# Setup of a cross-attention and gated-FFN kernel: positions spread by TensorE, separate banks for the folded queries, squares shared with VectorE, gathers of x after W_o

## The chip, the cores and the metric

The kernel runs on one core of one Trainium2 chip. The metric is the device time of one execution in microseconds (us). Engines are named as in the profile: PE is TensorE, DVE is VectorE, ACT is ScalarE, POOL is GpSimd, SP is SyncE, which here only issues DMAs.

## The reference, cut to what matters

```python
x = x + xattn(layernorm(x), ctx, itok, W_kvc, W_dq, W_uq, W_qr, W_uk, W_kr, W_uv, W_o)
x = x + ffn(layernorm(x), gate_w, gate_b, val_w, val_b, out_w, out_b)

def xattn(q, kv, seg_id, ...):             # 4 batches, 512 queries, 512 keys, 16 heads
    kv_c, q_c = kv @ W_kvc, q @ W_dq       # latents of 128 and 192
    q_nope, q_rope = q_c @ W_uq, rope(q_c @ W_qr)
    k_nope, v, k_rope = kv_c @ W_uk, kv_c @ W_uv, rope(kv_c @ W_kr)
    scores = (q_nope . k_nope + q_rope . k_rope) / sqrt(192)
    good = (k_ids <= seg_id) & (k_ids >= seg_id - 8)      # a window of keys for each query
    return (softmax(where(good, scores, -1e30)) @ v) @ W_o

def ffn(x, ...):                            # bit-linear: x rounded to 8 bits, weights to -1, 0, 1
    return bit_linear(silu(bit_linear(x, gate_w, gate_b)) * bit_linear(x, val_w, val_b), out_w, out_b)
```

`seg_id` is the input `itok`: one position in the keys for each of the 2048 queries. The inputs and the result are float32.

## The kernel before

**Stages.** A setup stage runs once. Then 16 tiles of 128 queries go through attention (`phase1`), and the same 16 tiles through the FFN (`phase2`). The change touches the setup alone.

**What the setup makes.** The queries of each batch are sorted by their position, so that a tile of 128 needs few keys. To sort, every query's key (position times 512 plus its index) is compared with all 512 keys of its batch: VectorE compares one quarter of a batch, ScalarE three (`ranks`). That needs the keys of a batch along the free dimension in all 128 partitions: `key_r`, made from `seg_r`, a copy of `itok` that a DMA broadcasts into every partition. One-hot matrices made of the ranks are then multiplied by TensorE into the sorted order `idx`, and GpSimd gathers x by it, a tile of 256 KB in each `gather_x`.

Beside that, TensorE makes the key latents (`latent_keys`), the rotary keys, the folded queries W_uq W_uk^T of 16 heads in four groups (`query_product(0)` to `(3)`), and the products W_uv W_o of 16 heads (`output_products`). All folded weights are split into a high and a low float16 part: ScalarE writes the high part, VectorE the low part (the helper `low`). The split needs a power-of-two scale for each matrix, which `scales` derives from sums of squares. `square` makes these on ScalarE in pieces of 1024 columns; `totals` adds them over the partitions on TensorE. `scales(0)` serves all but the products, `scales(1)`, which needs the squares of W_o, serves the products.

**Order.** Each engine runs its own list of instructions as it is written, and semaphores join the lists. All loads go out on SP's queue in one written order: `itok` in two forms, W_kvc, the contexts (4 MB) with small constants among them, W_uq, W_uk, W_dq, W_qr, W_uv, W_o (4 MB, semaphore `wo_ld`), biases. The gathers go out on GpSimd's queue.

**PSUM.** `uqk_banks` has two pairs of banks for the four groups of folded queries, so that group g waits until VectorE has read group g-2 (`uqk_ev`). The 64 last rows of a group are needed in both halves of the partitions of `uqk2h`; ScalarE writes them twice.

**The end of the setup** is, in VectorE's list: the low parts of groups 2 and 3, `q_low(0)`, `scales(1)`, the low parts of W_qr (`qr_parts`), then the low parts of the first eight products, then the rotary products of tile 0. In GpSimd's list the gathers stand ahead of `stage_keys(0)`, which waits for `qr_parts`.

Of the kernel before, what the change touches and what calls it, by code (L numbers as in the profile page):

```python
# [26 lines left out]
ALU = mybir.AluOpType  # L27
# [4 lines left out]
F16 = mybir.dt.float16  # L32
# [36 lines left out]
def build(nc, x, ctxT, itok, itokT, cs, cosn, sinn, wkvc, wdq, uqT, ukT, uvT, wo, qr, kr, gate, val, outw,  # L69
# [3 lines left out]
    with ctx:  # L73
# [13 lines left out]
        uqk_banks = ((ps_qa, ps_qb), (ps_s[0], ps_s[1]))  # L87
# [45 lines left out]
        seg_r = xf[:, 0:2048].bitcast(I32)  # L133
# [22 lines left out]
        vo = vof.bitcast(F16).rearrange("p (h s n) -> p h s n", h=H, s=2)  # L156
        ctx_sb = vof.rearrange("p (b k n) -> p b k n", b=BATCH, k=KD)
# [57 lines left out]
        def key_windows(W):  # L215
# [54 lines left out]
        names = """const_ld seg_ld first_ld0 first_ld1 first_ld2 first_ld3 krw_ld ctx_ld1 ctx_ld2 ctx_ld3 kvw_ld uw_ld uv_ld wo_ld x0_ld x_ld qw_ld cs_ld st_ld bias_ld stored  # L270
# [10 lines left out]
            squared sum_step tot_ps scale_step qr_hi qr_parts uqk_hi vo_hi qc_hi ol_hi  # L281
# [8 lines left out]
        def _(sp):  # L290
            sp.dma_start(seg_i[:, :], itokT).then_inc(S["seg_ld"], 16)
            sp.dma_start(seg_r, itok.partition_broadcast(P)).then_inc(S["seg_ld"], 16)
# [13 lines left out]
            sp.dma_start(uqT_sb, uqT.rearrange("(h p) n -> p h n", p=P)).then_inc(S["uw_ld"], 16)  # L306
            sp.dma_start(ukT_sb, ukT.rearrange("(h p) n -> p h n", p=P)).then_inc(S["uw_ld"], 16)
# [62 lines left out]

            sp.wait_ge(S["uqk_ps"], NG)
# [11 lines left out]
        def _(pe):  # L383
# [11 lines left out]

            pe.wait_ge(S["kvw_ld"], 16)
# [19 lines left out]
            def query_product(g):  # L416

                wait(pe, S["uqk_ev"], 2 * (g - 1))
                a, b = uqk_banks[g % 2]
                half = 64 * (g // 2)  # L420
                for j in range(GH):
# [5 lines left out]
                mm.then_inc(S["uqk_ps"], 1)  # L427
# [21 lines left out]
            def totals(n, columns):  # L449

                wait(pe, S["scale_step"], n)
                pe.wait_ge(S["sum_step"], n + 1)
                nc.tensor.matmul(ps_out[:, 0:2 * (columns.stop - columns.start)], ones[:, :], ssum[:, :, columns],
                                 start=True, stop=True).then_inc(S["tot_ps"], 1)

            pe.wait_ge(S["zeros"], 1)
            pe.wait_ge(S["uw_ld"], 32)
# [5 lines left out]
            pe.wait_ge(S["idx_ready"], 1)  # L463
# [23 lines left out]
            def phase1(W):  # L487
# [116 lines left out]
                pe.wait_ge(S["qr_parts"], 1)  # L604
                project(0, 0)
# [108 lines left out]
        def _(act):  # L714
# [20 lines left out]
            def square(src, side, n, columns=None, to=0):  # L735

                for c in columns or range(0, src.shape[1], 1024):
                    w = min(1024, src.shape[1] - c)
                    nc.scalar.activation(psplit[:, :, :].rearrange("p s n -> p (s n)")[:, 0:w], src[:, c:c + w], ACT.Square,  # L739
# [19 lines left out]
            act.wait_ge(S["sort_step"], 4)  # L759
# [19 lines left out]
            for g in range(NG):  # L779
                act.wait_ge(S["uqk_ps"], g + 1)  # L780
                half = 64 * (g // 2)
                a, b = uqk_banks[g % 2]
                nc.scalar.activation(uqk1[:, 0, g * GH:(g + 1) * GH, :], a[:, :].rearrange("p (h n) -> p h n", h=GH),
                                     ACT.Identity, scale=up[:, 1:2])
                for to in (0, 64):
                    ins = nc.scalar.activation(uqk2h[to:to + 64, g * GH:(g + 1) * GH, :],
                                               b[half:half + 64, :].rearrange("p (h n) -> p h n", h=GH),
                                               ACT.Identity, scale=up[half:half + 64, 1:2])
# [985 lines left out]
```

## Time and profile before

| | us |
|---|---|
| median of 3 runs | 743.7 (743.66 to 745.13) |
| profiled execution: its own time | 746.28 |
| profiled execution: span of the trace | 744.5 |
| PE busy in the span | 683.5 (92%) |
| DVE, ACT, POOL busy | 575.0, 508.1, 346.8 |

The profiled execution is 1.78 us longer than its span, and 2.6 us above the median of the runs. A time in a timeline counts from the start of the span; a value in square brackets behind a row is the engine's idle time ahead of it, and what ended that.

### The profile page before, as it was taken

Reading aid. Unit: us, or ns where it says so; the run is one execution under the profiler, and the core shown is the slowest. Engines: PE = TensorE matmul, PEld = TensorE weight load, DVE = VectorE, ACT = ScalarE, POOL = GpSimd, SP = SyncE. Lnnn points to the kernel's source line nnn. Section 1 sums busy time; section 2 is a strip of 40 time slices with the busy share of each in tenths; the row PEclk is TensorE's granted clock in tenths of the full one; section 3 lists DMA queues with packets and bytes.
Section 4 is the critical chain, followed back from the end, with each engine's and each line's share of the span. In section 5 each row is a group of like instructions: output and inputs, shape, how many; then the busy total and the mean of one; then the engine's idle time right before and its main releaser. Section 6 shows DMA issues by size and latency. Waiting matters only on the chain.

```text
span 744.5 us, 17565 instructions
## 1 busy us (share of the span) xinstructions
PE 683.5 (92%) x5800; PEld 420.1 (56%) x5818; DVE 575.0 (77%) x1347; ACT 508.1 (68%) x1177; POOL 346.8 (47%) x568
## 2 busy tenths in 40 slices
PE   5976869999999999899999999999899999999994
PEld 2444356676676676676766776776544444444442
DVE  4644877988888888878878978978768888888862
ACT  3688566666666666667877877877747767667671
POOL 2054155565565555554565565555323343442421
PEclk9955999999999999999999999999999999999998
DMA  9976025434334324324344344343213222232231
GB/s 320 335 264 225 1 37 119 86 94 121 90 85 127 104 65 130 110 56 116 54 130 113 61 123 113 62 122 114 44 29 72 57 70 64 63 85 56 70 64 54
DMA packets 121155, 76.40 MB, mean 103 GB/s; under 512 B 103456, under 2 KB 106656, under 8 KB 120992
## 3 DMA queue, kind: packets, MB, share of 16 engines
q1 hardware_dynamic: 117792, 65.50, 34.4%
q0 software_dynamic: 3328, 10.49, 4.4%
q8 instruction: 15, 0.25, 0.1%
q14 instruction: 20, 0.16, 0.1%
HBM read 47.08 MB, written 4.19 MB: 69 GB/s over the span
## 4 chain that ended last, share of the span: by engine, by line
PE 35%; issue 19%; POOL 17%; ACT 13%; DVE 11%; DMA 3%; POOLq 0%; ACTq 0%; DVEq 0%; SPq 0%
PE bank L653 14%; PE bank L665 6%; POOL tA L1056 4%; POOL pr_all L1087 4%; POOL qrt L1059 3%; PE bank L575 3%; ACT pr_all L878 3%; ACT win L847 2%; PE bank L391 2%; PE bank L484 2%; DVE mx L1486 2%; POOL cs_sb L1030 2%; DVE tB L1453 2%; DVE win L1460 2%; ACT psplit L739 1%
## 5 line engine op out<-in xcount | busy, mean ns | idle before, releaser
L575 PE MATMUL bank<-vo,win 128*128 128x512 f16 x768 | 176.2, 379 | 0.3 <-DVE win L1460 0.2
L878 ACT ACTIVATE pr_all<-bank,nm,factors 128x96 f32<-128x96 f32 x256 | 107.0, 428 | 93.0 <-DVE nm L1489 93.0
L575 PEld LDWEIGHTS bank<-vo,win 128*128 128x128 f16 x768 | 73.1, 98 | 76.6 <-DVE win L1460 0.5
L653 PE MATMUL bank<-tern,xnT 128*128 128x512 bf16 x496 | 112.6, 379 | 2.3 <-issue 2.2
L1056 POOL TENSOR_TENSOR tA<-tA,tB 128x256 f32<-128x256 f32 x64 | 49.9, 780 | 137.8 <-DVE tB L1453 137.8
L1460 DVE TENSOR_TENSOR win<-bank,win 128x512 f16<-128x512 f32 x64 | 44.3, 692 | 58.6 <-ACT win L847 58.6
L1091 POOL TENSOR_TENSOR psplit<-pr_all,psplit 128x384 f16<-128x384 f32 x64 | 58.6, 916 | 49.0 <-ACT psplit L853 49.0
L653 PEld LDWEIGHTS bank<-tern,xnT 128*128 128x128 bf16 x512 | 47.4, 98 | 60.2 <-issue 7.2
L523 PE MATMUL bank<-qcs,projw 128*128 128x128 f16 x768 | 75.7, 220 | 0.0
L1635 DVE SCALAR_TENSOR_TENSOR vo<-bank,small,vo 128x512 f32<-128x512 f32 x64 | 46.6, 749 | 26.5 <-ACT vo L941 15.4
L665 PE MATMUL bank<-tern,vo 128*128 128x512 bf16 x254 | 60.0, 379 | 1.4 <-ACT vo L976 1.0
L1087 POOL TENSOR_TENSOR pr_all<-pr_all,rc 128x384 f32<-128x384 f32 x64 | 52.9, 826 | 11.9 <-DVE rc L1517 11.9
L941 ACT ACTIVATE vo<-bank,small 128x512 f32<-128x512 f32 x64 | 42.1, 681 | 21.2 <-PE bank L653 21.1
L524 PE MATMUL bank<-qcs,projw 128*128 128x128 f16 x256 | 56.4, 220 | 0.0
L525 PE MATMUL bank<-qcs,projw 128*128 128x128 f16 x256 | 56.4, 220 | 0.0
L1453 DVE TENSOR_TENSOR tB<-bank,csT 64x256 f32<-64x256 f32 x128 | 54.0, 422 | 1.7
L564 PE MATMUL bank<-pt_sb,win 96*128 96x512 f16 x192 | 52.0, 379 | 2.6 <-DMA pt_sb<-psplit 2.6
L523 PEld LDWEIGHTS bank<-qcs,projw 128*128 128x128 f16 x768 | 54.3, 99 | 0.0
L853 ACT CAST psplit<-pr_all 128x384 f16<-128x384 f32 x64 | 32.6, 509 | 31.7 <-POOL pr_all L1087 30.8
L550 PE MATMUL bank<-win,ql 128*128 128x96 f16 x768 | 54.0, 207 | 0.0
L947 ACT ACTIVATE vo<-vo,magic,small 128x1024 f32<-128x1024 f32 x30 | 37.1, 1237 | 24.6 <-DVE small L1648 24.6
L553 PE MATMUL bank<-win,qrt 128*128 128x192 f16 x384 | 53.3, 249 | 0.0
(245 smaller groups left out, 1607.7 us busy)
## 6 DMA issues: line engine op xcount, KB each, us to landing
stage<-in_gate SPq DMA_DIRECT2D x16, 512.0 KB, 4.1
stage<-in_val SPq DMA_DIRECT2D x16, 512.0 KB, 4.8
stage<-in_outw SPq DMA_DIRECT2D x16, 512.0 KB, 5.7
tern<-in_wo SPq DMA_DIRECT2D x1, 4096.0 KB, 25.4
vo<-in_ctxT SPq DMA_DIRECT2D x3, 1024.0 KB, 11.4
stage<-in_uqT SPq DMA_DIRECT2D x1, 1536.0 KB, 15.9
x_all<-in_itok SPq DMA_DIRECT2D x1, 1024.0 KB, 5.4
vo<-in_ctxT SPq DMA_DIRECT2D x4, 256.0 KB, 6.8
```

The costliest lines, as they stand in the source:

```text
L523: nc.tensor.matmul(o, uqk1[:, w, h, :], qcs[:, 0, q, :], start=(w + q == 0), stop=False)
L524: nc.tensor.matmul(o, uqk2h[:, h, :], qcs[:, 1, 1, :], start=False, stop=False)
L525: mm = nc.tensor.matmul(o, uqk2l[:, h % 8, :], qcs[:, 1 + h // 8, 0, :], start=False, stop=True)
L575: mm = nc.tensor.matmul(ps_out[:, :], ol[u % 2][:, q, j, :], vo[:, h, w, :], start=(h + w + q == 0), stop=(h == H - 1 and w == 1))
L653: mm = nc.tensor.matmul(ps[half][:, :], xqT[:, k, :], w[:, k, c * 512:(c + 1) * 512], start=False, stop=(k == KD - 1))
L665: mm = nc.tensor.matmul(ps_o[:, :], hqT[:, k, :], tern_o[:, k, :], start=(k == 0), stop=(k == FK - 1))
L878: ins = nc.scalar.activation(pr[u % 2][:, j * KW:(j + 1) * KW], ps_s[u % 2][:, j * KW:(j + 1) * KW], ACT.Exp, scale=sexp, bias=nm[u % 2][: ...
L1056: nc.gpsimd.tensor_tensor(tA[:, :, :], tA[:, :, :], tB[:, :, :], ALU.add).then_inc(S["rope_sum"], 1)
L1087: nc.gpsimd.tensor_tensor(p3, p3, rc[u % 2][:, :].unsqueeze(2).to_broadcast([P, HU, KW]), ALU.mult).then_inc(S["p_ready"], 1)
L1091: nc.gpsimd.tensor_tensor(psplit[:, 1, :].rearrange("p (j k) -> p j k", j=HU)[:, :, 0:KW], p3, psplit[:, 0, :].rearrange("p (j k) -> p j k ...
L1453: ins = nc.vector.tensor_tensor(tB[here, :, :], ps_qb[there, 0:n * P].rearrange("p (j n) -> p j n", j=n), csT[there, 1, :].unsqueeze(1).to ...
L1460: nc.vector.tensor_tensor(ol[r][:, 1, :, :], ps_ol[:, 0:HU * P].rearrange("p (j n) -> p j n", j=HU), ol[r][:, 0, :, :], ALU.subtract).then ...
```

## The change

- SP no longer loads the broadcast copy of `itok` (1 MB). The 8 KB copy is spread by 16 TensorE matmuls (`val_c` broadcast as weights, times the identity) into four banks, and VectorE makes `key_r` from these batch by batch, so that ScalarE's `ranks(b)` wait for one batch.
- Each of the four groups of folded queries has banks of its own; groups no longer wait for `uqk_ev`. TensorE's order of groups, totals and edges is new, and `totals` write to another bank.
- ScalarE squares in pieces of up to 2048 columns. VectorE takes the squares of W_uk (two of 1024) and the last quarter of W_o (2048).
- ScalarE squares W_o in one go between groups 1 and 2, then turns out x, then groups 2 and 3, then W_qr, then `q_out(0)`. VectorE has `scales(1)` and `x_low(0)` ahead of groups 2 and 3, and `q_low(0)` after W_qr.
- ScalarE writes the 64 last rows of a group once; SP copies them to the other half by DMA (`uqk_dup`), for which TensorE waits ahead of `project(0, 0)`.
- GpSimd gathers tile 0 of x, computes `rstd` of tile 0, waits for `wo_ld`, and then gathers tiles 1 to 15.

```diff
-        uqk_banks = ((ps_qa, ps_qb), (ps_s[0], ps_s[1]))
+        uqk_banks = ((ps_qa, ps_qb), (ps_s[0], ps_s[1]), (ps_pt, ps_qb), (ps_out, ps_s[1]))
+        seg_banks = (ps_qb, ps_prep, ps_out, ps_pt)
...
-            sp.dma_start(seg_r, itok.partition_broadcast(P)).then_inc(S["seg_ld"], 16)
...
+            for g in range(NG):
+                sp.wait_ge(S["uqk_hi"], g + 1)
+                here, there = (slice(0, 64), slice(64, P)) if g < 2 else (slice(64, P), slice(0, 64))
+                sp.dma_start(uqk2h[there, g * GH:(g + 1) * GH, :], uqk2h[here, g * GH:(g + 1) * GH, :]).then_inc(S["uqk_dup"], 16)
...
+            pe.wait_ge(S["sort_step"], 1)
+            for b in range(BATCH):
+                for q in range(4):
+                    t = 4 * b + q
+                    mm = nc.tensor.matmul(seg_banks[b][:, q * P:(q + 1) * P], val_c[:, t, 1:2].to_broadcast([P, P]), identh[:, :],
+                                          start=True, stop=True)
+                mm.then_inc(S["seg_ps"], 1)
...
             query_product(0)
-            totals(0, slice(1, 5))
-
-            pe.wait_ge(S["pool_const"], 6)
+            pe.wait_ge(S["kr_mul"], 2 * BATCH)
+            query_product(1, range(0, 1))
             pe.wait_ge(S["seg_ready"], 1)
             pe.wait_ge(S["idx_ready"], 1)
+            totals(0, slice(1, 5))
+            query_product(1, range(1, GH))
...
                 pe.wait_ge(S["qr_parts"], 1)
+                pe.wait_ge(S["uqk_dup"], 16 * NG)
                 project(0, 0)
...
             for b in range(BATCH):
+                act.wait_ge(S["sort_step"], b + 3)
                 ranks(b)
+                if b == BATCH - 1:
+                    act.wait_ge(S["zeros"], 1)
+                    act.wait_ge(S["uq_ld"], 16)
+                    square(stf, 0, 1, (0,))
                 keys_copy(b)
...
-                for to in (0, 64):
-                    ins = nc.scalar.activation(uqk2h[to:to + 64, g * GH:(g + 1) * GH, :],
...
+                nc.scalar.activation(uqk2h[half:half + 64, g * GH:(g + 1) * GH, :],
+                                     b[half:half + 64, :].rearrange("p (h n) -> p h n", h=GH),
+                                     ACT.Identity, scale=up[half:half + 64, 1:2]).then_inc(S["uqk_hi"], 1)
...
             gather_x(0)
             gather_cs(0)
+            inv_std(0, S["veps_done"], S["rstd_ready"])
+            pool.wait_ge(S["wo_ld"], 16)
             for t in range(1, T):
                 if t == T - 2:
                     pool.wait_ge(S["wdq_parts"], 1)
                 gather_x(t)
-                if t == 5:
-                    inv_std(0, S["veps_done"], S["rstd_ready"])
...
+            for b in range(BATCH):
+                dve.wait_ge(S["seg_ps"], b + 1)
+                stepped(nc.vector.scalar_tensor_tensor(out=key_r[:, b * LQ:(b + 1) * LQ], in0=seg_banks[b][:, :], scalar=float(LQ),
+                                                       in1=lrow_i, op0=ALU.mult, op1=ALU.add))
+
+            def square_too(src, side, n, c):
+
+                nc.vector.scalar_tensor_tensor(out=dve_junk[:, 0:src.shape[1]], in0=src, scalar=1.0, in1=src, op0=ALU.mult, op1=ALU.mult,
+                                               accum_out=ssq[:, side, n, c:c + 1]).then_inc(S["squared_too"], 1)
```

The order on ScalarE from the wait for W_o on. In these rows `projw<-bank` is the high part of a group of folded queries (the row of 64 partitions its 64 last rows), `psplit` or `vo` from `tern` is a square of W_o, `xnT` is x turned, `qcs` is `q_out(0)`, and `projw<-win` is W_qr. Before:

```order
L739 ACTIVATE psplit,sums<-tern 128x1024 [waits wo_ld]
L739 ACTIVATE psplit,sums<-tern 128x1024 [waits squared] x2
L783 ACTIVATE projw<-bank4,up 128x512 [waits uqk_ps,squared]
L786 ACTIVATE projw<-bank5,up 64x512 x2
L718 CAST xnT<-bank7 128x512 [waits xt_done]
L739 ACTIVATE psplit,sums<-tern 128x1024
L739 ACTIVATE psplit,sums<-tern 128x1024 [waits squared]
L783 ACTIVATE projw<-bank0,up 128x512 [waits uqk_ps,squared]
L786 ACTIVATE projw<-bank1,up 64x512 x2
L739 ACTIVATE psplit,sums<-tern 128x1024
L739 ACTIVATE psplit,sums<-tern 128x1024 [waits squared] x2
L726 ACTIVATE qcs<-bank7 128x128 [waits qc_done,score_scale,squared]
```

The same place after the change:

```order
L757 ACTIVATE vo,sums<-tern 128x2048 [waits wo_ld]
L757 ACTIVATE vo,sums<-tern 128x2048 [waits squared] x2
L736 CAST xnT<-bank7 128x512 [waits xt_done,squared]
L802 ACTIVATE projw<-bank2,up 128x512 [waits uqk_ps]
L804 ACTIVATE projw<-bank5,up 64x512
L802 ACTIVATE projw<-bank6,up 128x512 [waits uqk_ps]
L804 ACTIVATE projw<-bank1,up 64x512
L814 ACTIVATE projw<-win,up 128x1024
L818 ACTIVATE projw<-win,up 64x512 x4
L744 ACTIVATE qcs<-bank7 128x128 [waits qc_done,score_scale]
```

Eight squares of W_o in three places have become three in one place, groups 2 and 3 read banks of their own (2 and 6) and have one row of 64x512 where they had two, and W_qr, which followed `q_out(0)`, stands ahead of it.

The order on GpSimd from the first gather on. `x_all` is a gather of a tile of x, `cs_sb` the gather of tile 0's rotary factors. Before:

```order
L1021 DMA x_all<-in_x,idx 128x512 [waits idx_ready]
L1027 COPY idx_cs<-idx_b 128x1
L1029 TENSOR_TENSOR carry_p<-mhalf 128x1 [waits cs_idx]
L1030 DMA cs_sb<-in_cs,idx_cs 128x256
L1021 DMA x_all<-in_x,idx 128x512 x5
L1035 TENSOR_TENSOR rstd<-ve,mhalf 128x1 [waits veps_done]
L1021 DMA x_all<-in_x,idx 128x512 x8
L1021 DMA x_all<-in_x,idx 128x512 [waits wdq_parts]
```

After the change:

```order
L1035 DMA x_all<-in_x,idx 128x512 [waits idx_ready]
L1041 COPY idx_cs<-idx_b 128x1
L1043 TENSOR_TENSOR carry_p<-mhalf 128x1 [waits cs_idx]
L1044 DMA cs_sb<-in_cs,idx_cs 128x256
L1049 TENSOR_TENSOR rstd<-ve,mhalf 128x1 [waits veps_done]
L1035 DMA x_all<-in_x,idx 128x512 [waits wo_ld]
L1035 DMA x_all<-in_x,idx 128x512 x12
L1035 DMA x_all<-in_x,idx 128x512 [waits wdq_parts]
```

In both lists one more gather follows, and then the wait of `stage_keys(0)` for `qr_parts`. All fifteen gathers but the first of x now stand behind `rstd` and the wait for W_o; before, five stood ahead of `rstd` and none waited for W_o.

## Rows read from the trace of the kernel before

**Rows 1.** Page: mean busy share of the DMA engines in 40 slices, in tenths

```profile
DMA  9976025434334324324344344343213222232231
```

**Rows 2.** Windows: stretch, busy of PE, PEld, DVE, ACT, POOL (count), clock, DMA share, GB/s

```profile
0.00:9.00 9.00, 0.02 (x1) 0.05 (x1) 3.62 (x18) 1.28 (x1) 5.46 (x26) 1.00 0.77 251
...
38.00:42.00 4.00, 0.00 (x0) 0.00 (x0) 0.17 (x1) 3.87 (x9) 3.23 (x5) 0.80 1.04 388
42.00:50.00 8.00, 7.90 (x26) 5.24 (x26) 4.74 (x24) 6.33 (x10) 3.83 (x4) 0.50 1.01 372
50.00:56.00 6.00, 4.68 (x15) 2.84 (x15) 4.07 (x8) 4.23 (x8) 2.46 (x2) 0.50 0.04 14
```

**Rows 3.** Chain that ended last, in order of time: start, us, what

```profile
8.98 9.13 PE bank L391 x16
...
63.95 1.16 ACT psplit L739 x2
```

**Rows 4.** DMA issues: tile from input, queue, count, KB each, median us to landing

```profile
tern<-in_wo SPq DMA_DIRECT2D x1, 4096.0 KB, 25.4
...
x_all<-in_itok SPq DMA_DIRECT2D x1, 1024.0 KB, 5.4
...
brow<-bsplit SPq DMA_DIRECT2D x24, 2.0 KB, 1.8
```

**Rows 5.** Timeline, ScalarE: start, us, line, op, tiles [idle before, releaser]

```profile
52.53 1.06 ACT L739 ACTIVATE psplit<-tern 128x1024 f16<-128x1024 f32 x1 [1.70 <-DMA tern<-in_wo]
...
56.77 1.38 ACT L786 ACTIVATE projw<-bank,up 64x512 f16<-64x512 f32 x2
...
58.17 0.59 ACT L718 CAST xnT<-bank 128x512 f16<-128x512 f32 x1
...
67.49 0.72 ACT L726 ACTIVATE qcs<-bank 128x128 f16<-128x128 f32 x3
...
68.75 1.14 ACT L802 ACTIVATE projw<-win,up 128x1024 f16<-128x1024 f32 x1
...
69.79 2.90 ACT L806 ACTIVATE projw<-win,up 64x512 f16<-64x512 f32 x4
```

**Rows 6.** Timeline, VectorE

```profile
6.62 0.18 DVE L1209 TENSOR_SCALAR xnT<-seg_i 128x16 f16<-128x16 int32 x1 [2.43 <-DMA x_all<-in_itok]
...
8.30 2.29 DVE L1213 SCALAR_TENSOR_TENSOR x_all<-x_all 128x2048 f32<-128x2048 f32 x1
...
37.28 0.17 DVE L1248 TENSOR_TENSOR idx_b<-bank,xnT 128x16 int32<-128x16 f32 x1
...
41.83 0.22 DVE L1259 TENSOR_REDUCE sums<-sums 128x8 f32<-128x64 f32 x1 [4.38 <-ACT psplit L739]
...
54.94 0.55 DVE L1307 TENSOR_SCALAR xn<-x_all,mv,rstd 128x512 f32<-128x512 f32 x1 [0.48 <-POOL rstd L1035]
...
72.79 2.71 DVE L1293 SCALAR_TENSOR_TENSOR projw<-win,up,projw 128x1024 f16<-128x1024 f32 x3 [1.06 <-ACT projw L806]
75.53 6.01 DVE L1293 SCALAR_TENSOR_TENSOR vo<-bank,up,vo 128x512 f16<-128x512 f32 x8
```

**Rows 7.** Groups by shape, first 84 us: line, shapes, count, busy us, mean ns

```profile
L739 ACT ACTIVATE psplit<-tern 128x1024 f16<-128x1024 f32 x12 | 12.7, 1057 | 2.0 <-DMA tern<-in_wo 1.7
...
L739 ACT ACTIVATE psplit<-win 128x512 f16<-128x512 f32 x1 | 0.6, 630 | 0.0
```

**Rows 8.** Two GpSimd lines: duration ns least/median/most, first and last start

```profile
L1035 POOL TENSOR_TENSOR rstd<-ve,mhalf x32: 550/577/1555, 53.4 to 703.2; 128x1 f32<-128x1 f32 x32
...
L1021 POOL DMA_INDIRECT x_all<-in_x,idx x16: 955/960/1273, 37.7 to 66.8; - x16
```

**Rows 9.** Timeline, GpSimd and PE

```profile
40.83 0.95 POOL L1021 DMA_INDIRECT x_all<-in_x,idx  x1 [0.31 <-issue]
...
61.68 2.73 PE L444 MATMUL bank<-xnT,wdq_sb 128*128 128x128 f16 x24
...
76.33 0.35 POOL L1069 TENSOR_TENSOR win<-kv_cT,up 128x96 f16<-128x96 f32 x1 [8.58 <-DVE projw L1293]
```

More of the change, by code:

```diff
@@ L414, in _, with query_product @@
                                  start=True, stop=True).then_inc(S["kr_ps"], 1)
-            def query_product(g):
-                wait(pe, S["uqk_ev"], 2 * (g - 1))
-                a, b = uqk_banks[g % 2]
+            def query_product(g, heads=range(GH)):
+                a, b = uqk_banks[g]
                 half = 64 * (g // 2)
-                for j in range(GH):
+                for j in heads:
                     h = g * GH + j
@@ L452, in totals @@
                 pe.wait_ge(S["sum_step"], n + 1)
[L453 removed]
+                nc.tensor.matmul(ps_ol[:, 64:64 + 2 * (columns.stop - columns.start)], ones[:, :], ssum[:, :, columns],
                                  start=True, stop=True).then_inc(S["tot_ps"], 1)
             pe.wait_ge(S["zeros"], 1)
[L457 removed]
+            pe.wait_ge(S["uq_ld"], 16)
+            pe.wait_ge(S["uk_ld"], 16)
             query_product(0)
[L459 to L461 removed]
+            pe.wait_ge(S["kr_mul"], 2 * BATCH)
+            query_product(1, range(0, 1))
             pe.wait_ge(S["seg_ready"], 1)
             pe.wait_ge(S["idx_ready"], 1)
+            totals(0, slice(1, 5))
+            query_product(1, range(1, GH))
+            pe.wait_ge(S["pool_const"], 6)
+            pe.wait_ge(S["scale_step"], 1)
             for n in range(2):
@@ L735, in square @@
             def square(src, side, n, columns=None, to=0):
-                for c in columns or range(0, src.shape[1], 1024):
-                    w = min(1024, src.shape[1] - c)
-                    nc.scalar.activation(psplit[:, :, :].rearrange("p s n -> p (s n)")[:, 0:w], src[:, c:c + w], ACT.Square,
+                for c in columns or range(0, src.shape[1], 2048):
+                    w = min(2048, src.shape[1] - c)
+                    nc.scalar.activation(act_junk[:, 0:w], src[:, c:c + w], ACT.Square,
                                          accum_out=ssq[:, side, n, to + c // 1024:to + c // 1024 + 1]).then_inc(S["squared"], 1)
@@ L808, in _ @@
             ins.then_inc(S["qr_hi"], 1)
+            act.wait_ge(S["score_scale"], 1)
+            q_out(0)
             def output_products_high(heads):
@@ L1260, in scales @@
                 dve.wait_ge(S["tot_ps"], n + 1)
-                stepped_s(nc.vector.tensor_copy(bound[:, :, a], ps_out[:, 0:2 * (a.stop - a.start)].rearrange("p (s n) -> p s n", s=2)))
+                stepped_s(nc.vector.tensor_copy(bound[:, :, a], ps_ol[:, 64:64 + 2 * (a.stop - a.start)].rearrange("p (s n) -> p s n", s=2)))
                 stepped_s(nc.vector.tensor_tensor(bound[:, 0, a], bound[:, 0, a], bound[:, 1, a], ALU.mult))
@@ L1361, in _ @@
                     norm(0, S["rstd_ready"], S["xn_ready"])
-                if g == 2:
-                    x_low(0)
-                    score_factors()
-            q_low(0)
-            dve.wait_ge(S["squared"], 11 + 2 + 8)
-            scales(1, slice(0, 1))
-            stepped_s(nc.vector.tensor_tensor(undo[:, 0:1], inv[:, 0:1], inv[:, 4:5], ALU.mult))
+                    dve.wait_ge(S["wo_ld"], 16)
+                    square_too(ternf[:, 6144:8192], 1, 0, 6)
+                    score_factors()
+                    dve.wait_ge(S["squared_too"], 3)
+                    dve.wait_ge(S["squared"], 6 + 1 + 3)
+                    scales(1, slice(0, 1))
+                    stepped_s(nc.vector.tensor_tensor(undo[:, 0:1], inv[:, 0:1], inv[:, 4:5], ALU.mult))
+                    x_low(0)
             dve.wait_ge(S["qr_hi"], 1)
@@ L1374, in _ @@
             ins.then_inc(S["qr_parts"], 1)
+            q_low(0)
             def output_products_low(heads):
```

59 lines of the change are left out of this document (25 added, 34 removed).

## The prediction

> **What bounds the kernel now.** I read the page first: the first two of the 40 slices, 37 us, are those in which the DMA engines are full, at 9 tenths [rows 1]. The change touches the setup alone, so I read that stretch by the chain of waits and by each engine's timeline. The chain runs through TensorE's latent keys, then through ScalarE's squares, and so into the products [rows 3]. The reader should look for three places.
>
> First, the front: VectorE starts 2.43 us late for the broadcast `itok`, then needs 2.29 us for all its keys at once; TensorE's first matmul starts at 8.98 and works on without a gap [rows 3, 6]. Second, W_o: it is issued at 27.15 and lands 25.4 us later, and ScalarE, idle for 1.70 us by then, squares it from 52.53 on [rows 4, 5]. Third, the end: ScalarE's list from 52.53 (squares, groups 2 and 3, `q_out(0)`, W_qr) holds back VectorE, whose low parts of W_qr start at 72.79 and whose products start at 75.53 and then run back to back [rows 5, 6]. From 75.53 on nothing is changed. So the question is when VectorE starts the products in the changed kernel; what that start gains, the kernel gains, as long as GpSimd and the new copies are in time.
>
> **The load of W_o.** Until W_o is in, the DMA engines' share is full, at 388 and 372 GB/s from 38 to 50 us; after 50 there is next to no traffic [rows 2]. So what is taken from ahead of W_o brings it forward by bytes. Taken away are the broadcast `itok` of 1024 KB [rows 4] and the five gathers that GpSimd issued from 40.83 on, ahead of `rstd` [rows 9]; each is 128x512 float32, 256 KB. That is 1.05 and 1.31 MB, 2.36 MB in all; at 388 GB/s [rows 2] they are worth 2.7 + 3.4 = 6.1 us. W_o then lands at 52.5 - 6.1 = 46.4. Bounds: if the gathers took nothing from W_o, 52.5 - 2.7 = 49.8; if the first megabyte went at the 251 GB/s of the first 9 us [rows 2], it was worth 4.2 us, and W_o lands at 44.9. I take 46.4, since the gathers ran in the stretch that shows the 388.
>
> **ScalarE after W_o.** A square of 1024 columns takes 1.06, one of 512 takes 0.63 [rows 7]; the slope, 0.43 for 512, gives 1.92 for 2048, and with 0.12 until the next starts (1.16 and 0.02 for a pair of instructions in the chain, against 1.06) a step of 2.04 [rows 3, 7]. Three are 6.1: squares end at 52.5. Then x turned, 0.6 [rows 5]; two groups, each of one 128x512 and one 64x512 row where it had two of the latter (1.38 for two [rows 5]), so 1.4 each: 55.9. Then W_qr, 1.14 + 2.90 as in the trace [rows 5]: 59.95. Then `q_out(0)`, from 67.49 to 68.75 in the trace, a little under 1.4: 61.3. Before, the same list took from 52.53 to 72.7, 20.2 us; now W_qr is ready 13.5 us after W_o. Of these 6.7 us, 3.3 come from the squares (eight steps of 1.18 against 6.1), 1.4 from the two rows that the copies replace, 1.3 from `q_out(0)`, which now follows, and the rest from waits between them.
>
> **VectorE after W_o.** It has to end its quarter of W_o and the score factors before ScalarE's squares are done. First, when does `scales(0)` start, at 41.83 in the trace after a wait of 4.38 for ScalarE [rows 6]? TensorE does its 16 spreading matmuls from 4.4 to 6.3 (24 such, 128x128 float16, take 2.73 at the clock of 0.50 [rows 9], so 16 take 1.8), and the latent keys, which run back to back [rows 3], start then and not at 8.98: 2.7 us earlier, 3.4 if the clock rises as much earlier. VectorE's index, ended by 37.45 [rows 6], comes at 34.0 to 34.7, and its second square of W_uk, 1.2 (half of the 2.29 that 2048 columns take [rows 6]), ends at 35.3 to 36.0. ScalarE, without W_uk and in larger pieces, has 6.5 us of squares left after the last key copy and is done by then. From `scales(0)` to the end of the norm the trace has 13.7 us (41.83 to 55.5 [rows 6]); that gives 49.0 to 49.7, or 47.5 if TensorE keeps its clock and no group is waited for (it fell to 0.50, the 1.2 GHz level, after the idle stretch at 38 to 42 [rows 2], which the new order fills). The square of 2048 columns adds 2.3, the factors 1.6: 51.4 to 53.6, beside ScalarE's 52.5. `scales(1)` takes 2.2 and x low 0.7 (small operations that the rows leave out), then two groups of two rows of 0.75 (6.01 for eight [rows 6]): 58.4 to 59.5. ScalarE's W_qr, 59.95, is later than both. So the front has half a us to one and a half to spare, and I cost its edits (spread, banks, order of totals, VectorE's squares) at nothing of their own: W_o's landing covers them. If W_o came at once, VectorE would be next, 1.1 us ahead.
>
> **The end.** W_qr's low parts, 2.71 [rows 6], then `q_low(0)`, 0.6: products start at 63.3 to 63.4 on VectorE. TensorE's `latent_q(0)`, 2.73 and the two turns of the factors, starts on x low at 55.5 and is done by 58.5, ahead of ScalarE's 59.95; the products' first banks are full by 61. So the start moves from 75.53 to 63.4: 12.1 us.
>
> **GpSimd** has fifteen gathers behind W_o. One takes 0.96 and 0.31 to the next [rows 8, 9], so 15 take 19: from 46.9 (after `rstd`) to 66.0. Then the key staging, which started at 76.33 in the trace on VectorE's `qr_parts` [rows 9] and whose first two operations (0.9) VectorE needs 7 us into the products: at 71. Now done by 67.5; 3 us to spare. Their landing is needed later still, in tile 0.
>
> **The copies.** The last goes out at 56.0, 64 KB. The nearest row of an SBUF to SBUF copy is the bias row, 1.8 us [rows 4]; the far bound is W_o's 25.4 behind a full queue [rows 4]. TensorE waits for it at 67.6, when its eight products are done. I take 3 us, so the price is nothing.
>
> **Where the notes and the trace bear on this.** `rstd` took 1555 ns in the setup and 577 in the middle of its 32 times; the longest gather took 1273 against 960 [rows 8]. Both stood beside VectorE's work on SBUF operands (the low part of W_dq, the norm at 54.94 [rows 6]). The Trainium skill, GPSIMD Engine Reference, Key points, says that GpSimd shares its SBUF interfaces with VectorE, with contention when VectorE runs a two-port mode or reads two SBUF inputs; by that rule, with which these two rows agree, gathers that now lie beside VectorE's square of W_o and its W_qr parts are held up. What that would cost is worked out from rows as rival 2.
>
> **Rivals.**
> 1. The gathers took nothing from W_o. For it: they are few packets on another queue, and the share was full before they began too [rows 2]. Against: full means that bytes displace bytes. W_o at 49.8: everything 3.4 later, 8.7 us gained, 735.0.
> 2. GpSimd is late: each of the two VectorE stretches (2.3 and 2.71 us) holds the gathers for its whole length. The gathers end at 71.0, and the keys come at 72.3, where VectorE wants them at 71: 1.3 us lost, 732.9. For it, the two long rows; against, that half of the sixteen gathers took 0.96 or less, with VectorE at work beside most of them [rows 8].
> 3. W_o comes at 44.9, and VectorE's list, the shorter one then, sets the rest: 1.1 us more, 730.5. For it, the slow first 9 us [rows 2].
> 4. The front is late: the spread stands in TensorE's way ahead of the latent keys, and the clock is still low when they come, so that it all moves by 3 us less. VectorE ends its groups at 61.4 to 62.5, 1.5 to 2.5 after W_qr: about 733.6. Against: context and weights land earlier by the megabyte too.
> 5. Slower: the last copy waits behind the gathers and what SP has queued, as W_o did, 25.4 us. It lands at 81.4 and not by 67.6, 13.8 us late, which is more than the 12.1 gained: 745.4. It decides from a landing at 79.7 on. Against: a bias row took 1.8, and W_o waited behind megabytes.
> 6. No change: something past 75.53 holds the first tile, the gathers' landing for instance. Against: the last gather is issued no later than before (66.0 against 66.8 [rows 8]).
>
> **How the numbers follow.** The profiled execution took 746.28; less 12.1 that is 734.2. It stood 2.6 above the median of the runs, 743.7, so for the median I say 743.7 - 12.1 = 731.6. Chances: forecast with rival 3 at its edge 0.76, rival 1 0.09, rival 2 0.06, rival 4 0.05, rival 5 0.02, rival 6 0.02. The range of 729.6 to 735.2 reaches from a little under rival 3 to a little over rival 1. Changes under 0.2% (1.5 us) can't be told from none here: faster 0.96, the same 0.02, slower 0.02.
>
> **What would show it.** W_o landing near 46.4 and ScalarE's first square of it there; three squares of 1.9; W_qr's high part ending near 60; VectorE's products starting near 63.4; the gathers ending near 66 and the key staging waiting for nothing later than that; no wait of TensorE for the copies at `project(0, 0)`; a granted clock of 1.00 where it was 0.50 after 42. It would be wrong if W_o landed after 48, if VectorE's squares ran far over 1.2 and 2.3 us, or if any engine waited for GpSimd's keys or for the copies.

## The result, and the profile after

The changed kernel took 733.78 us (median of 4 runs, 731.22 to 735.22) beside 744.41 of the kernel before in the same runs: a ratio of 0.9852, 95% interval 0.9836 to 0.9869, 10.6 us less. 731.6 was forecast, 729.6 to 735.2 the range. The profiled run took 734.55, its span 732.8.

The setup came out as worked out. Windows, the same stretches as in [rows 2]:

```profile
38.00:42.00 4.00, 4.00 (x24) 2.68 (x23) 2.42 (x15) 3.34 (x5) 0.20 (x1) 1.00 1.05 391
42.00:50.00 8.00, 3.99 (x22) 2.37 (x20) 7.41 (x19) 3.25 (x3) 4.28 (x3) 0.89 0.57 183
50.00:56.00 6.00, 0.63 (x4) 0.60 (x5) 3.12 (x20) 5.89 (x9) 4.48 (x6) 0.50 0.59 168
```

TensorE, idle from 38 to 42 before, is now busy there at a clock of 1.00, and the DMA share falls in the second stretch: W_o is in. DMA issues, against [rows 4]; the second row is the new copies:

```profile
tern<-in_wo SPq DMA_DIRECT2D x1, 4096.0 KB, 21.7
...
projw<-projw SPq DMA_DIRECT2D x4, 64.0 KB, 5.0
```

ScalarE's timeline, against [rows 5]:

```profile
46.72 1.91 ACT L757 ACTIVATE vo<-tern 128x2048 f16<-128x2048 f32 x1 [5.38 <-DMA tern<-in_wo]
...
52.82 0.59 ACT L736 CAST xnT<-bank 128x512 f16<-128x512 f32 x1
...
57.18 2.90 ACT L818 ACTIVATE projw<-win,up 64x512 f16<-64x512 f32 x4
```

The first square of W_o stands at 46.72 (forecast 46.4, before 52.53), W_qr's high part ends at 60.08 (59.95). VectorE's timeline, against [rows 6]:

```profile
35.67 0.22 DVE L1284 TENSOR_REDUCE sums<-sums 128x8 f32<-128x64 f32 x1
...
47.24 2.29 DVE L1233 SCALAR_TENSOR_TENSOR vo<-tern 128x2048 f16<-128x2048 f32 x1
...
52.89 0.17 DVE L1284 TENSOR_REDUCE sums<-sums 128x2 f32<-128x16 f32 x1 [1.83 <-ACT vo L757]
...
60.11 2.71 DVE L1319 SCALAR_TENSOR_TENSOR projw<-win,up,projw 128x1024 f16<-128x1024 f32 x3 [1.26 <-ACT projw L818]
...
63.48 6.02 DVE L1319 SCALAR_TENSOR_TENSOR vo<-bank,up,vo 128x512 f16<-128x512 f32 x8
```

GpSimd's timeline, against [rows 8, 9]:

```profile
48.51 1.84 POOL L1035 DMA_INDIRECT x_all<-in_x,idx  x1 [0.30 <-issue]
50.66 0.96 POOL L1035 DMA_INDIRECT x_all<-in_x,idx  x1 [0.30 <-issue]
...
67.44 0.37 POOL L1083 TENSOR_TENSOR win<-kv_cT,up 128x96 f16<-128x96 f32 x1
```

VectorE waits twice for ScalarE, 1.83 and 1.26 us: that is the slack of everything on its side. The products start at 63.48; 63.4 was forecast, 75.53 it was. So 12.05 us are gained there, and yet the span is only 11.7 shorter, and the medians 10.6. Where the rest goes shows when one operation of each tile is followed through the run. Here it is GpSimd's `rstd`, which comes once for each tile; the control is a second profile of the changed kernel (below).

| start, us | before | after | gained | control | gained |
|---|---|---|---|---|---|
| first product, VectorE | 75.53 | 63.48 | 12.05 | 63.38 | 12.15 |
| `rstd` 1 | 101.20 | 87.32 | 13.88 | 87.22 | 13.98 |
| `rstd` 8 | 294.59 | 282.15 | 12.44 | 281.63 | 12.96 |
| `rstd` 10 | 353.86 | 342.89 | 10.97 | 339.81 | 14.05 |
| `rstd` 16 (FFN begins) | 519.90 | 508.67 | 11.23 | 505.64 | 14.26 |
| `rstd` 31 | 703.15 | 691.16 | 11.99 | 688.87 | 14.28 |
| span | 744.5 | 732.8 | 11.7 | 730.3 | 14.2 |

The rest of the setup adds 1.8, and the loops then take or give up to 3 us. The largest piece lies between `rstd` 8 and 10: there the first of attention's two loops over tiles ends, TensorE waits for VectorE's scale of the FFN weights, and the second loop begins. Windows of the changed kernel there, then of the control:

```profile
302.00:304.00 2.00, 0.18 (x2) 0.18 (x2) 0.91 (x3) 0.96 (x2) 0.91 (x1) 1.00 1.00 410
304.00:306.00 2.00, 1.17 (x11) 0.93 (x12) 1.51 (x8) 0.00 (x0) 0.00 (x0) 0.54 0.74 156
306.00:308.00 2.00, 2.00 (x20) 1.95 (x19) 0.75 (x3) 0.00 (x0) 0.00 (x0) 0.50 0.01 1
308.00:310.00 2.00, 2.00 (x21) 2.00 (x20) 1.32 (x5) 1.59 (x8) 0.00 (x0) 0.50 0.00 0
310.00:312.00 2.00, 2.00 (x14) 1.28 (x13) 1.72 (x7) 1.28 (x4) 1.64 (x3) 0.75 0.00 0
```

```profile
302.00:304.00 2.00, 0.39 (x2) 0.30 (x2) 1.00 (x4) 0.45 (x1) 0.91 (x1) 1.00 0.83 338
304.00:306.00 2.00, 1.47 (x25) 1.43 (x26) 1.54 (x9) 0.00 (x0) 0.00 (x0) 1.00 0.68 131
306.00:308.00 2.00, 2.00 (x33) 1.76 (x31) 1.91 (x5) 1.10 (x5) 0.00 (x0) 1.00 0.00 0
```

TensorE's two waits there, in the changed kernel and then in the control:

```profile
303.82 0.39 PE L631 MATMUL bank<-asum,ones 128*128 128x3 f32 x2 [1.87 <-DVE asum L1596]
305.04 0.48 PE L557 MATMUL bank<-mask,identb 128*128 128x384 bf16 x1 [0.83 <-DVE gam L1598]
```

```profile
303.32 0.39 PE L631 MATMUL bank<-asum,ones 128*128 128x3 f32 x2 [1.99 <-DVE asum L1596]
304.53 0.32 PE L557 MATMUL bank<-mask,identb 128*128 128x384 bf16 x1 [0.83 <-DVE gam L1598]
```

The same program, after nearly the same waits of TensorE (1.87 and 0.83 us in the one, 1.99 and 0.83 in the other), has its clock at 0.50 (1.2 GHz) for some 6 us in one execution and at 1.00 in the other. From `rstd` 8 to 10 this costs 2.56 us (60.74 against 58.18).

### The profile page after: what moved, and what is told of

It reads as the page before. It is cut to its first block, busy times and chain, and to the rows that moved or that the text cites. A ratio compares the mean times of both kernels' runs of the same rounds, so it can differ in the third digit from the quotient of the medians.

```text
span 732.8 us, 17610 instructions
## 1 busy us (share of the span) xinstructions
PE 679.0 (93%) x5834; PEld 416.6 (57%) x5834; DVE 579.0 (79%) x1355; ACT 497.9 (68%) x1151; POOL 348.0 (47%) x568
## 4 chain that ended last, share of the span: by engine, by line
PE 30%; issue 19%; POOL 17%; ACT 13%; DVE 11%; DMA 4%; SPq 3%; POOLq 0%; ACTq 0%; DVEq 0%
PE bank L671 15%; PE bank L683 7%; POOL pr_all L1101 5%; POOL tA L1070 5%; POOL qrt L1073 4%; DMA tern<-in_wo 3%; ACT pr_all L892 3%; ACT win L861 2%; PE bank L592 2%; POOL cs_sb L1044 2%; DVE mx L1514 2%; DVE tB L1481 2%; DVE win L1488 2%; PE bank L666 2%; DVE x_all L1628 1%
## 5 line engine op out<-in xcount | busy, mean ns | idle before, releaser
L671 PE MATMUL bank<-tern,xnT 128*128 128x512 bf16 x512 | 116.1, 380 | 0.0
```

The costliest lines, as they stand in the source:

```text
L671: mm = nc.tensor.matmul(ps[half][:, :], xqT[:, k, :], w[:, k, c * 512:(c + 1) * 512], start=False, stop=(k == KD - 1))
```

## The experiments

The theory: the products start a fixed time after W_o has landed; this time is ScalarE's list; the rest of the change is hidden; and what the loops give back is TensorE's clock. The landing itself moves from profile to profile, so each row gives the distance from the first square of W_o to the first product beside it. The ratio is to the kernel before in the same runs.

| run | first square | first product | distance | median us | ratio, 95% interval |
|---|---|---|---|---|---|
| before | 52.53 | 75.53 | 23.00 | | 1 |
| after | 46.72 | 63.48 | 16.76 | 733.78 | 0.9852, 0.9836 to 0.9869 |
| control | 46.62 | 63.38 | 16.76 | 734.69 | 0.9863, 0.9848 to 0.9877 |
| gathers_first | 51.12 | 67.88 | 16.76 | 739.13 | 0.9912, 0.9896 to 0.9928 |
| broadcast_back | 48.65 | 65.41 | 16.76 | 736.45 | 0.9886, 0.9868 to 0.9903 |
| no_copies | 45.86 | 64.02 | 18.16 | 736.71 | 0.9888, 0.9872 to 0.9905 |
| quarter_back | 47.82 | 66.62 | 18.80 | 733.96 | 0.9849, 0.9831 to 0.9868 |
| front_late | 48.46 | 65.23 | 16.77 | 735.70 | 0.9869, 0.9849 to 0.9890 |
| two_pairs | 47.37 | 66.25 | 18.88 | 736.50 | 0.9879, 0.9865 to 0.9893 |
| before_gathers_behind | 51.37 | 76.05 | 24.68 | 745.16 | 1.000, 0.999 to 1.001 |
| warm | 47.62 | 64.94 | 17.32 | 733.00 | 0.9831, 0.9818 to 0.9845 |
| qr_first | 47.24 | 63.46 | 16.22 | 735.01 | 0.9854, 0.9836 to 0.9871 |
| best | | 61.98 | | 728.43 | 0.9771, 0.9745 to 0.9797 |
| best_split | | 59.96 | | 727.08 | 0.9750, 0.9736 to 0.9764 |

**control**, the changed kernel unedited.

> The changed kernel again, nothing edited, to see how far its landing of W_o, its loops' clock and its time move by themselves. In the six profiles so far of kernels that leave the loads alone, ScalarE's first square of W_o stood at 45.86 to 48.46. Theory (the start of the products is the landing plus 16.76, and the loops give back what the low clock between them takes): distance 16.76 again, time 732 to 736, by landing and clock. Rival (the distance itself is chance): another distance by over 0.3.

The distance came out at 16.76 again and the two medians agree within their intervals; below, the changed kernel stands at the mean of the two, 0.9858. The eight profiles that leave the loads alone have W_o's first square at 45.86 to 48.46, 47.2 in the mean.

**gathers_first.** Five gathers ahead of `rstd` and of W_o again:

```diff
-            inv_std(0, S["veps_done"], S["rstd_ready"])
-            pool.wait_ge(S["wo_ld"], 16)
             for t in range(1, T):
...
                 gather_x(t)
+                if t == 5:
+                    inv_std(0, S["veps_done"], S["rstd_ready"])
```

> The changed kernel, with five of GpSimd's gathers of x issued ahead of rstd and of W_o's landing again, as before the change. Theory (the five gathers' 1.31 MB stand in W_o's way byte for byte, 3.4 us at 388 GB/s, and W_o's landing sets the start of the products): ScalarE's first square of W_o at 50.1 and not at 46.7, VectorE's products from 66.9 and not from 63.5, time 3.4 us over the changed kernel's 733.8: 737.2. Rival (rival 1 of the prediction: the gathers take nothing from W_o, the broadcast's bytes and ScalarE's list made the gain): 46.7, 63.5, 733.8.

The first square came at 51.12, 3.9 us over the mean of the eight, the distance stayed, and the time rose by 0.54% (0.9912 less 0.9858), 4.0 us. The rival falls: the gathers stood in W_o's way, by about their bytes (3.4 us were expected, and the landing itself spreads over 2.6).

**broadcast_back.** The megabyte again. Nobody computes with it; only GpSimd's first gather, which writes the same rows, waits for it:

```diff
+            sp.dma_start(xf[:, 0:2048].bitcast(I32), itok.partition_broadcast(P)).then_inc(S["old_ld"], 16)
             sp.dma_start(wkvc_sb[:, :, :], wkvc.rearrange("(k p) n -> p k n", p=P)).then_inc(S["kvw_ld"], 16)
...
+            pool.wait_ge(S["old_ld"], 16)
             gather_x(0)
```

> The changed kernel, with the 1024 KB broadcast load of the positions put back into SP's queue at its old place; nobody computes with it (the positions are still spread by TensorE; only GpSimd's first gather into the same rows waits for it). Theory (bytes ahead of W_o): first square of W_o at 49.4 (2.7 us later, 1.05 MB at 388 GB/s; up to 50.9 if the megabyte goes at the 251 GB/s of the first 9 us), products from 66.2, time 736.5. Rival (the earlier start of the front, VectorE and TensorE not waiting for the megabyte, made the gain, not the bytes): W_o at most 1 us later and products no later than 64.5, time under 734.8.

The time rose by 0.28%, 2.1 us; even the lower end of its interval lies 0.7 above that mean. The landing in the one profile, 48.65, is 1.4 over the mean of the eight but only 0.2 over the latest of them, so it is the time that speaks against the rival's 734.8, not the profile. The front ran 3.1 us later too (TensorE's sums of the first scales at 39.17, after 36.03), with W_o 1.9 later, and the distance stayed at 16.76: a front that lags 1.2 us more behind W_o holds nothing up.

**front_late.** 32 more matmuls ahead of the latent keys:

```diff
                 mm.then_inc(S["seg_ps"], 1)
+            for q in range(32):
+                nc.tensor.matmul(ps_s[1][:, 0:P], val_c[:, 0, 1:2].to_broadcast([P, P]), identh[:, :], start=True, stop=True)
```

> The changed kernel, with 32 more spreading matmuls (128x128, their result unused) on TensorE ahead of the latent keys. In its trace 16 took 1.89 us, so 32 take 3.8, of which TensorE's wait of 1.09 for context 1 swallows its part: the front is 2.7 late. Theory (W_o's landing and ScalarE's list set the start of the products, the front has slack: 1.83 us at VectorE's wait for ScalarE's squares of W_o and 1.26 at its wait for W_qr): the products start 16.8 to 17.1 us after the first square of W_o (16.76 in the changed kernel), time within 0.4 of the changed kernel's. Rival (the front carries the gain): products 19.5 after the first square, time 2.7 more, 736.5. The landing itself moved by up to 1 us between profiles of kernels that leave it alone, so the distance counts more than the time.

They took 3.36 us, the sums of the first scales came 1.3 later (37.33, after 36.03), and the distance stayed at 16.77. The slack is there; by the distance a front 1.3 us later costs nothing. The time, 0.8 us over the mean with a landing late by 1.3, decides nothing by itself.

**no_copies** and **quarter_back**, ScalarE's list made longer in two ways:

```diff
-                nc.scalar.activation(uqk2h[half:half + 64, g * GH:(g + 1) * GH, :],
+                for to in (0, 64):
+                    ins = nc.scalar.activation(uqk2h[to:to + 64, g * GH:(g + 1) * GH, :],
...
-                pe.wait_ge(S["uqk_dup"], 16 * NG)
+                pe.wait_ge(S["uqk_hi"], NG)
```

> The changed kernel, with ScalarE writing both halves of the folded queries' high part again (two rows of 64x512 more in groups 2 and 3 behind W_o), and no copies by DMA. Theory (ScalarE's list behind W_o sets W_qr, which VectorE waits for by 1.26 us): W_qr's high part ends 1.4 us later, at 61.5, products from 64.9, time 735.2. Rival (VectorE's own list is as long, so that ScalarE's rows are hidden): products by 63.7, time 733.9. A third reading (the copies cost the loops something): below 733.8.

```diff
-                    square(ternf[:, 0:8192], 1, 0, (0, 2048, 4096))
+                    square(ternf[:, 0:8192], 1, 0, (0, 2048, 4096, 6144))
...
-                    square_too(ternf[:, 6144:8192], 1, 0, 6)
...
```

> The changed kernel, with ScalarE squaring all four quarters of W_o, and VectorE none of it. Theory (ScalarE's list behind W_o sets the end): everything behind the squares 2.0 us later, products from 65.5, time 735.8. Rival (VectorE's square of 2.3 us and its factors are as much in the way as ScalarE's fourth square): products within 0.5 of 63.5, time 733.8 to 734.3.

The distances grew by 1.40 and 2.04, to the hundredth what the rows cost on ScalarE: its list sets them, and no rival does. The times are less clear: no_copies rose by 0.30% (2.2 us), quarter_back fell by 0.09%, within its interval of none. In the profile of quarter_back `rstd` 1 is 3.13 later than after, 1.10 by the landing and 2.04 by the square; at `rstd` 10 only 1.16 are left, as the changed kernel's profile takes 60.74 us from `rstd` 8 to 10 and this one 59.50: both lose the clock there, the changed kernel's for longer. A median of five runs did not show 2 us of the setup beside what landing and clock add.

**two_pairs.** The banks as before, with their wait:

```diff
-        uqk_banks = ((ps_qa, ps_qb), (ps_s[0], ps_s[1]), (ps_pt, ps_qb), (ps_out, ps_s[1]))
+        uqk_banks = ((ps_qa, ps_qb), (ps_s[0], ps_s[1]))*2
...
+                wait(pe, S["uqk_ev"], 2 * (g - 1))
```

> The changed kernel, with two pairs of banks for the folded queries as before, and TensorE waiting for VectorE's low part of a group before it takes the banks of that group again. Theory (own banks fill TensorE's time ahead of W_o, which has no one waiting): TensorE's groups 2 and 3 later, but done before ScalarE has squared W_o, products 16.8 to 17.0 us after the first square (16.76), time within 0.4 of the changed kernel's. Rival (the banks are a part of the gain, by the norm's turn and the sums that stand behind the groups on TensorE, or by its clock): the distance 0.5 us longer or more.

Here the theory fell. The distance grew by 2.12, the time by 0.21% (1.6 us). TensorE's timeline in it:

```profile
43.64 0.70 PE L437 MATMUL bank<-tern,stage 128*128 128x128 f32 x2 [3.65 <-DVE projw L1321]
...
54.32 1.12 PE L449 MATMUL bank<-identf,xn 128*128 128x128 f32 x4
```

ScalarE's timeline in it:

```profile
55.53 0.59 ACT L738 CAST xnT<-bank 128x512 f16<-128x512 f32 x1 [2.09 <-PE bank L449]
```

TensorE waits 3.65 us for VectorE's low parts, its clock falls to 0.50 from 44 on, groups 2 and 3 last until 54, and the turn of x stands behind them: ScalarE, done with its squares, waits 2.09 us for it. The clock alone does not do this: in warm, below, it fell at 37 with the banks kept apart, and ScalarE waited 0.59.

**before_gathers_behind**, the gathers' place alone, in the kernel before (the same edit, the other way round):

> The kernel before, with one part of the change alone: GpSimd's gathers behind rstd and W_o. Theory (bytes bring W_o 3.4 to 4.4 us forward, but ScalarE, with its old list, comes only 1.70 after its last square and waits no longer): first square of W_o at 50.8 and not 52.5, products from 73.8 and not 75.5, time 1.7 under the kernel before. Rival (the gathers' place is worth its 3.4 to 4.4 us alone, as gathers_first had it in the changed kernel): 3.4 to 4.4 under. Second rival (rstd, earlier by the same move, lets VectorE start its later work earlier): more than 1.7, with the distance from the first square to the products under 23.0.

The time did not move, so no reading of the time held. But the first half of the theory did. The load of W_o, issued at 27.0, and ScalarE's first square of it:

```profile
tern<-in_wo SPq DMA_DIRECT2D x1, 4096.0 KB, 22.0
...
51.37 1.06 ACT L739 ACTIVATE psplit<-tern 128x1024 f16<-128x1024 f32 x1
```

W_o landed at 49.0 and not at 52.5 (25.4 us behind an issue at 27.15): 3.5 us earlier, where the five gathers' 1.31 MB at 388 GB/s are 3.4. ScalarE no longer waited for it; its own list brought it to the square at 51.37, 1.16 earlier than before. So in this row the first square is not the landing. And yet the first product came half a us later. ScalarE's timeline:

```profile
62.36 0.69 ACT L783 ACTIVATE projw<-bank,up 128x512 f16<-128x512 f32 x1 [2.21 <-PE bank L425]
```

With two pairs of banks and the clock at 0.50 TensorE's group 3 came no earlier, and ScalarE waited for it 2.21 us (0.73 before). Alone, W_o's bytes are worth nothing to the old lists. The banks are not all that they lack: two_pairs, which has the old pairs, is still 1.2% faster than the kernel before.

**warm.** 17 matmuls in the two waits between the loops:

```diff
+                pe.wait_ge(S["qc_ready"], WCH + 1)
+                for n in range(11):
+                    nc.tensor.matmul(ps_pt[:, P:4 * P], identb[:, :], identb[:, 0:1].to_broadcast([P, 3 * P]), start=True, stop=True)
                 pe.wait_ge(S["asum_red"], 1)
-                pe.wait_ge(S["qc_ready"], WCH + 1)
...
+                for n in range(6):
+                    nc.tensor.matmul(ps_pt[:, P:4 * P], identb[:, :], identb[:, 0:1].to_broadcast([P, 3 * P]), start=True, stop=True)
                 pe.wait_ge(S["gam_a"], 1)
```

> The changed kernel, with 17 matmuls (128x384, result unused) on TensorE in its two waits (1.87 and 0.83 us) between the two loops over tiles, where the granted clock then stood at 0.50 from 304.6 to 311. Theory (what the loops gave back of the 12 us is the clock at this place): clock 1.00 there, the step from tile 8 to tile 9 (rstd to rstd on GpSimd) 29.9 to 30.5 and not 31.9, from tile 9 to tile 10 27.8 and not 28.84, time 731.5 to 732.5 and less scatter. Rival (the waits for VectorE set the steps, not the clock): steps as they were, 733.9.

The clock stayed at 1.00 from 302 to 312; the steps were 30.33 and 27.66 (after: 31.90 and 28.84, control: 30.33 and 27.85). The time fell by 0.27% against the mean, 2.0 us, and its 5 runs lie within 1.7 us of each other, where the 8 of the changed kernel spread over 4.5. In this profile the clock had fallen at 37, in the setup, and the distance was 17.32.

**qr_first.** W_qr's two parts moved ahead of W_o's squares (ScalarE) and of `scales(1)` (VectorE); the lines are the same, in another place.

> The changed kernel, with W_qr's high part (4.05 us) moved on ScalarE into its wait of 5.38 us ahead of W_o's squares, and the low part on VectorE to ahead of the sums of W_o. Theory (ScalarE's list behind W_o sets the start of the products): products from 14.5 to 15.2 us after the first square of W_o (16.76 in the changed kernel), time 1.6 to 2.2 less, 731.6 to 732.2; then VectorE's list and TensorE's latent q set the start. Rival (VectorE's list is as long, and its 2.71 us only change places): 16.7, 733.8. Second rival (GpSimd, whose gathers would now lie beside these 2.71 us, is late with the keys): products early, but a wait of VectorE for GpSimd ahead of its low part of the keys, and 0.5 us less at most.

Between theory and rival: 16.22, and no gain in time (0.9854). ScalarE's timeline shows what took over:

```profile
60.76 0.72 ACT L744 ACTIVATE qcs<-bank 128x128 f16<-128x128 f32 x3 [4.13 <-PE bank L460]
```

ScalarE, 4 us ahead now, waits for TensorE's latent q, 2.72 us at a clock of 0.50 behind x low, which VectorE's 2.71 us of W_qr had put off. A list cut short on one engine is worth only the slack of the next one.

**best**, to use all this: W_o in four loads, each squared as it lands, so that one square and not three is left behind the landing; W_qr's doubled rows by DMA; GpSimd's keys after nine gathers; and the matmuls of warm.

```diff
-            sp.dma_start(wo_sb, wo.rearrange("(h p) n -> p h n", p=P)).then_inc(S["wo_ld"], 16)
+            for q in range(4):
+                sp.dma_start(wo_sb[:, 4 * q:4 * q + 4, :], wo.rearrange("(h p) n -> p h n", p=P)[:, 4 * q:4 * q + 4, :]).then_inc(S[f"wo_ld{q}"], 16)
...
+                    for q in range(4):
+                        act.wait_ge(S[f"wo_ld{q}"], 16)
+                        square(ternf[:, 0:8192], 1, 0, (2048 * q,))
```

> The changed kernel, with W_o loaded in four pieces of 1 MB so that ScalarE squares each as it lands (all four quarters, VectorE none), the two doubled rows of W_qr's high part copied by DMA, GpSimd's staging of the keys after nine gathers, and the matmuls of the run named warm between the loops. Theory (what stands behind W_o's landing on ScalarE and VectorE sets the start of the products): one square and not three is left behind the landing, 4.1 us less on ScalarE, then VectorE's list of 10.8 us from 47 on is the longer one: products from 59.0 to 60.2 at a landing of 46.7, 3.3 to 4.5 earlier, time 727.8 to 729.3 with 1.5 from the clock between the loops. Rival (the pieces land later than the whole, or GpSimd's keys and the copies then are waited for): products at 62 or later, time 731 to 732.5.

The median was as expected, but the profile was not: products at 61.98, and runs from 725.16 to 732.05. TensorE's timeline in best, its wait for the first sums within group 1:

```profile
37.33 0.36 PE L472 MATMUL bank<-sums,ones 128*128 128x8 f32 x2 [1.58 <-DVE sums L1300]
```

Windows of best around it:

```profile
36.00:40.00 4.00, 2.67 (x15) 1.74 (x15) 1.40 (x8) 3.74 (x6) 1.99 (x4) 0.96 0.97 361
40.00:44.00 4.00, 4.00 (x15) 2.89 (x14) 2.62 (x16) 4.00 (x5) 0.00 (x0) 0.50 1.04 393
```

**best_split**, with one more head of group 1 put ahead of that wait:

```diff
-            query_product(1, range(0, 1))
+            query_product(1, range(0, 2))
```

> The run named best, with one more head of the second group of folded queries put on TensorE ahead of its wait for the sums of the first scales (two heads of four and not one, 0.8 us of work). In the profile of best that wait was 1.58 us at 37.3, the granted clock then fell to 0.50 until 60, TensorE's groups ended at 51.6 and not near 46, and ScalarE waited 2.16 us for the turned x. Over eleven profiles the clock stayed at 1.00 behind waits of 0.33 to 0.78 and one of 1.16, and fell behind 1.14, 1.58 and 1.58. Theory (this wait and the clock behind it made the profile of best slow and its times scatter from 725.2 to 732.1): the wait under 0.8, clock 1.00 from 36 to 46, no wait of ScalarE for the turned x, products from 59.5 to 60.5 at a landing near 47, median 725.5 to 727.5. Rival (the scatter is the landing of W_o and the clock in the loops alone): products near 62 or a median of 728 and over.

TensorE's timeline in best_split, the same row:

```profile
37.08 0.36 PE L472 MATMUL bank<-sums,ones 128*128 128x8 f32 x2 [0.34 <-DVE sums L1300]
```

Windows of best_split:

```profile
36.00:40.00 4.00, 3.66 (x22) 2.51 (x22) 1.95 (x11) 3.56 (x6) 2.20 (x4) 1.00 0.99 369
40.00:44.00 4.00, 4.00 (x23) 2.48 (x21) 3.79 (x16) 4.00 (x5) 0.00 (x0) 1.00 1.05 395
```

The wait is 0.34, the clock stays, ScalarE's turn of x waits for nothing, and the products start at 59.96. The 5 runs lie within 726.43 and 727.86. Its median is 18.3 us under that of the kernel before (745.38 in these runs), and at 0.9750 against 0.9858 it is 1.1% faster than the changed kernel. One run each of ideas that stand together here: how the gain of best parts among its four edits was not measured.

## Why the prediction was right, and where it was not

- **W_o's landing**: right by bytes (46.72 for 46.4), shown by gathers_first, by W_o's landing in before_gathers_behind (49.0 for 52.5) and, by its time, broadcast_back. What the text did not have is that it moves by itself, 45.86 to 48.46; that this profile met 46.4 to 0.3, and with it the start of the products to 0.1, is in part luck. At the mean landing of 47.2 and the distance of 16.76 they would start at 63.97.
- **ScalarE's list**: right to 0.2 us (13.36 from the first square to W_qr's end; 59.95 less 46.4 is 13.55), shown by no_copies and quarter_back.
- **The front costs nothing**: right for the spread, shown by front_late for a front 1.3 us later; a longer lag was not tried. It was wrong for the banks, which the same sentence costed at nothing: two_pairs has 2.1 us for them. The step took x's turn to be ready when ScalarE's squares end, and that holds because TensorE, with a bank pair for each group, no longer waits at 40 us; the clock that it keeps is the smaller part (the distance of warm, without it, is 0.56 longer). The windows had shown this (idle 38 to 42, then 0.50); the sum used the result and gave the edit no price.
- **Copies and GpSimd**: both hidden. A copy took 5.0 us (3 taken), and TensorE waited for none. The gathers ended at 67.4 (66.0) and the staging at 69.2 (67.5), with VectorE there at 71.5. Gathers beside VectorE's operations on SBUF took longer: one 1.84 us beside the square of W_o, one 1.49 beside W_qr's low parts, against 0.96. This agrees with the Trainium skill (GPSIMD Engine Reference, Key points), by which GpSimd shares its SBUF interfaces with VectorE. Rival 2 had this mechanism and priced it too high: it held the gathers for 5.0 us, and they ended 1.4 late; the time to spare, 2.4 us in the end, covered that.
- **"What that start gains, the kernel gains"**: this is the step that was off, by 1.5 us (12.1 forecast, 10.6 measured, 10.5 in the runs of the control). The forecast of 731.6 is off by 2.2, and the other 0.7 are the kernel before, 744.41 in these runs and not 743.7. The step took a start from one profile and the time from a median. The profiled execution of the kernel before lies 1.9 us above the median of its runs, that of the changed kernel 0.8; the two profiled executions differ by 11.7. So 1.1 of the 1.5 us come of which executions were profiled. The gain was 13.9 at `rstd` 1, more than the products' start, as the last matmuls of the second eight products ran at a clock of 1.00. TensorE before, and after the change:

```profile
87.06 5.40 PE L484 MATMUL bank<-tern 128*128 128x512 f32 x8 [1.86 <-DVE vo L1293]
```

```profile
74.89 3.70 PE L501 MATMUL bank<-tern 128*128 128x512 f32 x8 [1.74 <-DVE vo L1319]
```

After that the clock between the loops is the largest piece. From `rstd` 8 to 10 the kernel before took 59.27 us, the changed kernel 60.74, the control 58.18. Seven more profiles of kernels made from the changed one, all but warm and the two best, took 59.25 to 60.80, and the nine 59.62 in the mean; before_gathers_behind took 59.55. So this place is a part of why executions scatter, but on the average it costs the changed kernel hardly more than the one before, and it is not where the shortfall comes from. Filling it is a gain of its own: warm took 57.99 there, and 2.0 less in all. Of the 1.0 us between `rstd` 1 and 3 and the 0.4 from there to 8 no run tells the cause.

## What to carry to other kernels

An edit that "only fills idle time" has a price: take it out of the sum and ask which wait comes back; here the banks were worth 2 of the 12 us. Take a start and a time from the same execution: a median less a gain that one profile shows mixes two. A gain in a setup is best measured there, by the distance between two landmarks of the trace, as the total moves by several us with the landing of a load and the clock. And a wait of TensorE of a us or two can cost more than itself where work that others need stands behind it: fill it with work that is due anyway.

## What the runs showed of the hardware

- Whether TensorE's clock falls after a short wait is not settled by the length of the wait. At the wait for the first sums it stayed at 1.00 behind 0.33 to 0.78 us and, in gathers_first, 1.16; it fell to 0.50 behind 1.14 (warm) and 1.58 (quarter_back, best). Between the loops it fell behind waits of 1.87 and 0.83 in the changed kernel and did not behind 1.99 and 0.83 in the control; in no_copies, behind the same 1.99 and 0.83, it fell. What decides was not tried.
- The same queue of loads brought W_o in between 45.86 and 48.46. The mean rate from 20 to 35 us was 333 GB/s in the profile with the first (no_copies), 326 in the control (46.62), 321 in warm (47.62) and 310 and 313 in quarter_back and front_late (47.82 and 48.46); 23 GB/s over 15 us are 0.35 MB, 0.9 us at 388, so this is a part of it. Why the rate dips was not tried.
